# A state-space stage written as one straight pipeline over its sixteen chunks

**Profile.** The page is one execution under the profiler, slowest core; times in us unless marked ns, Lnnn a source line. Parts: engine busy times, 40 slices in busy tenths (PEclk is TensorE's granted clock), DMA queues, the critical chain, the costliest instruction groups (busy, mean ns, idle before and its releaser), DMA issues. The chain is left out here.

```text
span 9898.1 us, 146027 instructions
## 1 busy us (share of the span) xinstructions
PE 8393.6 (85%) x27182; PEld 4519.9 (46%) x27182; DVE 7765.6 (78%) x50227; ACT 5790.9 (59%) x36367; POOL 0.2 (0%) x4
## 2 busy tenths in 40 slices
PE   6879599636888888888888888888888888888887
PEld 5763344323444444444444444444444444444442
DVE  4543444558888888888888888888888888888884
ACT  2113155315666666666666666666666666666661
POOL 0000000000000000000000000000000000000000
PEclk8769699768999999999999999999999999999997
DMA  0000000000000000000000000000000000000000
GB/s 26 0 17 0 3 13 13 3 2 30 18 18 18 27 18 18 18 18 18 25 20 18 18 18 18 18 27 18 18 18 18 18 19 25 18 18 18 18 10 12
DMA packets 22069, 165.21 MB, mean 17 GB/s; under 512 B 5742, under 2 KB 10134, under 8 KB 12246
## 3 DMA queue, kind: packets, MB, share of 16 engines
q1 hardware_dynamic: 17803, 152.03, 4.0%
q10 hardware_dynamic: 3403, 4.59, 0.1%
HBM read 154.50 MB, written 2.11 MB: 16 GB/s over the span
## 5 line engine op out<-in xcount | busy, mean ns | idle before, releaser
L1869 PE MATMUL scan_carr<-top_constants 128*128 128x512 f32 x12288 | 5779.4, 606 | 0.0
L1869 PEld LDWEIGHTS scan_carr<-top_constants 128*128 128x128 f32 x12288 | 2179.1, 191 | 1959.4 <-issue 1959.4
L1865 PE MATMUL scan_carr<-scan_hist,top_constants 128*128 128x32 f32 x4096 | 836.8, 287 | 793.2 <-DVE scan_hist L2009 793.2
L1862 PEld LDWEIGHTS scan_carr<-top_constants 128*128 128x128 f32 x4096 | 778.4, 190 | 1048.7 <-issue 1048.7
L1865 PEld LDWEIGHTS scan_carr<-scan_hist,top_constants 128*128 128x128 f32 x4096 | 609.2, 188 | 1020.3 <-DVE scan_hist L2009 1020.3
L1910 ACT ACTIVATE scan_in_act<-scan_to_act 128x16 f32<-128x16 f32 x2048 | 344.1, 168 | 992.3 <-DVE scan_to_act L1978 992.3
L2009 DVE SCALAR_TENSOR_TENSOR scan_hist<-scan_rec,scan_ug 128x32 f32<-128x32 f32 x2048 | 394.2, 192 | 450.3 <-ACT scan_rec L1922 366.2
L1897 ACT ACTIVATE scan_to_dve<-scan_to_act 128x16 f32<-128x16 f32 x2048 | 344.1, 168 | 682.5 <-DVE scan_to_act L1963 682.5
L1862 PE MATMUL scan_carr<-top_constants 128*128 128x32 f32 x4096 | 623.6, 234 | 69.4 <-PEq L54 69.4
L1963 DVE TENSOR_TENSOR_SCAN scan_to_act<-scan_power 128x48 f32<-128x48 f32 x2048 | 547.5, 267 | 102.2
L1976 DVE TENSOR_TENSOR scan_pairs<-scan_to_dve,scan_units 128x32 f32<-128x32 f32 x4096 | 577.7, 183 | 0.0
(11 more groups left out here) (628 smaller groups left out, 13825.3 us busy)
## 6 DMA issues: line engine op xcount, KB each, us to landing
scan_rows<-recurrence_rows SPq DMA_DIRECT2D x64, 2048.0 KB, 7.2
l_packed<-in_L_attn SPq DMA_DIRECT2D x8, 774.5 KB, 4.3
top_constants<-in_constants SPq DMA_DIRECT2D x1, 2239.0 KB, 11.4
l0f_w<-in_L_ffn_W SPq DMA_DIRECT2D x1, 2048.0 KB
l0f_w<-in_L_ffn_W ACTq DMA_DIRECT2D x1, 2048.0 KB
mod_w<-in_L_wmod SPq DMA_DIRECT2D x4, 384.0 KB, 4.7
l0a_w_in<-in_L_attn_W_in SPq DMA_DIRECT2D x1, 1160.0 KB, 5.6
top_x<-in_x ACTq DMA_DIRECT2D x1, 1024.0 KB, 10.3
```

The lines of the kernel that those rows point to most:

```text
L1862: nc.tensor.matmul(carr[s % 2][:, 0:32], c.mean, c.eps32, start=True, stop=False)
L1865: nc.tensor.matmul(carr[s % 2][:, 0:32], c.mean, hist[b][:, r].rearrange("p c n -> p (c n)"), start=False, stop=True).then_inc(carrier, 1)
L1869: nc.tensor.matmul(carr[(s + 1) % 2][:], c.mean, c.square, start=True, stop=True)
```

**Timings so far.**

| what | before |
|---|---|
| time, median of 3 runs (lowest to highest) | 9890.75 us (9889.07 to 9893.27) |
| the profiled execution's own time; its span | 9899.94 us; 9898.1 us |
| mean granted TensorE clock over the span | 0.945 |
| TensorE, VectorE, ScalarE busy, share of the span | 85%, 78%, 59% |
| first and last instruction of the sixteen chunks | 91.6 us and 665.7 us from the span's start |

**Computes.**

```python
z = u @ W_in                      # x | B (16 heads x 64) | C (16 heads x 64) | dt (16)
x = silu(causal_conv4(x))         # done by the stage ahead of this one
delta = softplus(dt + delta_param);  a_bar = exp(-delta * abs(dt))
def step(h, inp):                 # one token, all heads
    a_t, x_t, b_t, c_t = inp
    h = a_t[:, :, None, None] * h + x_t[..., None] * b_t[:, :, None, :]
    return (h, einsum('bhds,bhs->bhd', h, c_t))
y = sigmoid(u @ W_gate) * y
y = y * rsqrt(mean(y * y, axis=-1, keepdims=True) + RMS_EPS) * norm_w
return y @ W_out                  # added to the residual, times a gate
```

**Change tried.** The hardware loop becomes a straight program for all sixteen chunks in one block, without a meeting of the engines between chunks; semaphores count on through all chunks. TensorE makes the projections of chunk i+1 between the scores of chunk i, and turns and projects out chunk i-1 in the same place. These results go through two PSUM tiles in turn (`ring`), in the order of the list `jobs`; ScalarE reads each one (gates with their exponential, B, C, keys, x, the turned y), except the output, which VectorE adds. Tiles in SBUF that two chunks need at once are doubled. The copies of the chunk's slices of `h` and `xc` are gone; the matmuls read the slices in place. The second part's PSUM tiles are kept, with the column sums and the carried-in part in one bank, and the own part and the state's update in another. The diff, with the removed lines (shown above) and unchanged helpers left out:

```diff
--- before.py
+++ after.py
@@ -341,266 +341,391 @@
+    A_JOBS = "g bt0 bt1 ct0 ct1 bk0 bk1 x".split()
+    jobs = [(n, 0) for n in A_JOBS]
+    for i in range(NT):
+        jobs += [("turn", i - 1), ("out", i - 1)] if i else []
+        jobs += [(n, i + 1) for n in A_JOBS] if i + 1 < NT else []
+    jobs += [("turn", NT - 1), ("out", NT - 1)]
+    place = {job: n for n, job in enumerate(jobs)}
+    reads = [{"g": 2, "out": 0}.get(n, 1) for n, i in jobs]
+    read_by_act = [sum(reads[:n + 1]) for n in range(len(jobs))]
...
+        bt, ct = [[st.sb(f"{n}{b}", P, 8, P) for b in range(2)] for n in "bt ct".split()]
+        bk = [st.sb(f"bk{b}", P, 8 * P) for b in range(2)]
+        xt, gt = [[st.sb(f"{n}{b}", P, HEADS * DH) for b in range(2)] for n in "xt gt".split()]
+        z, la = [[st.sb(f"{n}{b}", P, HEADS) for b in range(2)] for n in "z la".split()]
...
+        ring = [st.ps(f"ring{b}", P, CH) for b in range(2)]
+        p_row, p_sc = [[st.ps(f"p_{n}{b}", P, 4, P) for b in range(2)] for n in ("row", "sc")]
+        col_in, y_st = st.ps("col_in", P, CH), st.ps("y_st", P, CH)
+        p_col, p_in = col_in[:, 0:HEADS], col_in[:, 256:512]
+        p_y, p_st = y_st[:, 0:256], y_st[:, 256:512]
+        bank = lambda job: ring[place[job] % 2]
...
+                def free(job):
+                    n = place[job]
+                    if n >= 2:
+                        name, i = jobs[n - 2]
+                        if name == "out":
+                            pe.wait_ge(out_read, i + 1)
+                        else:
+                            pe.wait_ge(ring_read, read_by_act[n - 2])
+                def gates(i):
+                    free(("g", i))
+                    p = bank(("g", i))
+                    nc.tensor.matmul(p[:, 0:HEADS], h[:, i * P:(i + 1) * P], w_dt, start=True, stop=True)
+                    nc.tensor.matmul(p[:, 256:512], h[:, i * P:(i + 1) * P], w_gate, start=True, stop=True).then_inc(made, 1)
+                def turned_projection(name, w, k, i):
+                    free((name, i))
+                    for q in range(4):
+                        last = nc.tensor.matmul(bank((name, i))[:, q * P:(q + 1) * P], w[:, (4 * k + q) * P:(4 * k + q + 1) * P],
+                                                h[:, i * P:(i + 1) * P], start=True, stop=True)
+                    last.then_inc(made, 1)
...
+                def turn_y(i):
+                    free(("turn", i))
+                    pe.wait_ge(y_scaled, i + 1)
                     for k in range(2):
+                        last = nc.tensor.transpose(bank(("turn", i))[:, k * P:(k + 1) * P], y[:, k * P:(k + 1) * P], c.ident)
+                    last.then_inc(made, 1)
+                def project_out(i):
+                    free(("out", i))
+                    pe.wait_ge(ring_read, read_by_act[place[("turn", i)]])
                     for k in range(2):
+                        last = nc.tensor.matmul(bank(("out", i))[:, 0:P], w_out[:, k], yt[:, k], start=(k == 0), stop=(k == 1))
+                    last.then_inc(made, 1)
+                def rows_and_scores(i, q):
+                    n, b = 4 * i + q, i % 2
+                    if n >= 2:
+                        pe.wait_ge(diff_done, n - 1)
+                    for r in range(4):
+                        hd = head_at(q, r)
+                        last = nc.tensor.matmul(p_row[q % 2][:, r], la[b][:, hd:hd + 1].broadcast_to([P, P]), c.upto,
+                                                start=True, stop=True)
+                    last.then_inc(srow_done, 1)
+                    if n >= 2:
+                        pe.wait_ge(mix_done, n - 1)
+                    if q == 0:
+                        pe.wait_ge(ring_read, read_by_act[place[("ct1", i)]])
+                    for r in range(4):
+                        hd = head_at(q, r)
+                        rows = slice((hd % 2) * DS, (hd % 2 + 1) * DS)
+                        last = nc.tensor.matmul(p_sc[q % 2][:, r], bt[b][rows, hd // 2], ct[b][rows, hd // 2],
+                                                start=True, stop=True)
+                    last.then_inc(score_done, 1)
+                def own_part(i, q):
+                    pe.wait_ge(mix_done, 4 * i + q + 1)
+                    if q == 0:
+                        pe.wait_ge(ring_read, read_by_act[place[("x", i)]])
+                        if i:
+                            pe.wait_ge(carry_done, 4 * i)
+                    for r in range(4):
+                        hd = head_at(q, r)
+                        last = nc.tensor.matmul(p_y[:, hd * DH:(hd + 1) * DH], dec[:, 4 * q + r],
+                                                xt[i % 2][:, hd * DH:(hd + 1) * DH], start=True, stop=True)
+                    last.then_inc(own_done, 1)
...
+                for i in range(NT):
+                    b, more = i % 2, i + 1 < NT
+                    pe.wait_ge(la_ready, i + 1)
+                    if i:
+                        pe.wait_ge(carry_done, 4 * i - 3)
+                    nc.tensor.matmul(p_col, c.upto, la[b][:], start=True, stop=True).then_inc(scol_done, 1)
+                    rows_and_scores(i, 0)
+                    rows_and_scores(i, 1)
+                    if i:
+                        turn_y(i - 1)
+                    rows_and_scores(i, 2)
+                    if i:
+                        project_out(i - 1)
+                    own_part(i, 0)
+                    if more:
+                        gates(i + 1)
+                        turned_projection("bt0", w_b, 0, i + 1)
+                    rows_and_scores(i, 3)
+                    own_part(i, 1)
+                    if more:
+                        turned_projection("bt1", w_b, 1, i + 1)
+                        turned_projection("ct0", w_c, 0, i + 1)
+                        turned_projection("ct1", w_c, 1, i + 1)
+                    pe.wait_ge(scol_read, i + 1)
+                    if i:
+                        pe.wait_ge(state_ready, i)
+                    for pair in range(8):
+                        cols = slice(pair * 2 * DH, (pair + 1) * 2 * DH)
+                        last = nc.tensor.matmul(p_in[:, cols], ct[b][:, pair], state[:, cols], start=True, stop=True)
+                    last.then_inc(inter_done, 1)
+                    own_part(i, 2)
+                    own_part(i, 3)
+                    if more:
+                        key_projection("bk0", 0, i + 1)
+                        key_projection("bk1", 1, i + 1)
+                        turn_x(i + 1)
+                    pe.wait_ge(xw_ready, i + 1)
+                    pe.wait_ge(carry_done, 4 * i + 3)
+                    for pair in range(8):
+                        cols = slice(pair * 2 * DH, (pair + 1) * 2 * DH)
+                        last = nc.tensor.matmul(p_st[:, cols], bk[b][:, pair * P:(pair + 1) * P], xw[:, cols],
+                                                start=True, stop=True)
+                    last.then_inc(state_done, 1)
+                turn_y(NT - 1)
+                project_out(NT - 1)
...
+                def read(job):
+                    act.wait_ge(made, place[job] + 1)
+                    return bank(job)
+                def read_gates(i):
+                    p = read(("g", i))
+                    if i >= 2:
+                        act.wait_ge(normed, i - 1)
+                    nc.scalar.activation(gt[i % 2][:], p[:, 256:512], ACT.Exp, scale=-1.0).then_inc(ring_read, 1)
+                    nc.scalar.activation(z[i % 2][:], p[:, 0:HEADS], ACT.Copy).then_inc(ring_read, 1)
+                def read_turned(name, to, k, i):
+                    p = read((name, i))
+                    if i >= 2:
+                        act.wait_ge(score_done, 4 * (i - 1))
+                        act.wait_ge(inter_done, i - 1)
+                    nc.scalar.activation(to[i % 2][:, 4 * k:4 * k + 4].rearrange("p q n -> p (q n)"), p[:],
+                                         ACT.Copy).then_inc(ring_read, 1)
+                def read_key(name, k, i):
+                    p = read((name, i))
+                    if i >= 2:
+                        act.wait_ge(state_done, i - 1)
+                    nc.scalar.activation(bk[i % 2][:, k * CH:(k + 1) * CH], p[:], ACT.Copy).then_inc(ring_read, 1)
...
+                def read_y(i):
+                    p = read(("turn", i))
+                    if i:
+                        act.wait_ge(made, place[("out", i - 1)] + 1)
+                    nc.scalar.activation(yt[:].rearrange("p k n -> p (k n)"), p[:, 0:256], ACT.Copy).then_inc(ring_read, 1)
...
+                for i in range(NT):
+                    more = i + 1 < NT
+                    decays(i, 0)
+                    decays(i, 1)
+                    act.wait_ge(scol_read, i + 1)
+                    if i:
+                        act.wait_ge(carry_done, 4 * i)
+                    nc.scalar.activation(es[:], scol[:], ACT.Exp).then_inc(expd, 1)
+                    if i:
+                        read_y(i - 1)
```

(205 more changed lines are left out.)

154 lines of the change are left out of this document (7 added, 147 removed).

**Outcome.** Faster: a run takes 1.2% less time than it did.

The changed kernel takes 9765.51 us, the median of three runs (9761.17 to 9788.79), against 9890.75 us before: 125 us less. The ratio over all runs is 0.9881 with a 95% interval of 0.9868 to 0.9895, which is 118 us less, between 104 and 131; three runs, of which one lies 23 us above the median, do not tell it more closely. The forecast was 9764 us. The profiled execution took 9765.51 us, its span is 9763.9 us.

The account below looks back on a forecast made before the run. TensorE was taken to bound the state-space stage: 25.3 us a chunk at mean clock 0.92 gives 27.5, sixteen take 440, plus about 12 makes 452 against 579. Saving about 127 us, it predicted 9764 us, range 9725 to 9835.

Parts of the forecast that it names:

- TensorE bounds the stage, and a straight program lets it run through: State-space stage: TensorE, busy 30.1 of 36.2 us a chunk, bounds it; removing chunk and block borders means it seldom waits.
- 25.3 us of TensorE work a chunk at full clock: State-space stage: sum of TensorE's rows, scores, projections, carried-in and own parts, state update and other work per chunk, 25.3 us.
- the rest (gates, keys, transposes, output): TensorE's remaining work in each chunk, about 4.8 us, estimated from its columns at the projections' rate.
- A mean clock of 0.92: TensorE's mean granted clock in the stage rises from 0.75 to 0.92; thin matmuls may bring half clock for some microseconds.
- 27.5 us a chunk and 452 us for the stage: State-space stage: 25.3 us over the mean clock gives 27.5 a chunk, 440 for sixteen, plus about 12: 452 against 579.
- filling and draining: Start and end of the stage's sixteen-chunk pipeline, about 12 us on top of 440 us.
- The other side: Stage's clock averages below 0.70; at half clock throughout, 50.6 us a chunk, kernel about 10134 us; chance of slower 0.03.

**Why the prediction came out right.**

**The main cause.** The change is faster by 125 us because TensorE no longer stands idle while the engines meet between chunks and between the two blocks of a chunk. Its idle time in the stage fell from 95 to 5 us, 90 of the 122 us that the stage lost, and 78 of these 90 stood at the borders between chunks and between blocks; the other 32 us are the same matmuls at a higher granted clock, 0.81 instead of 0.75. With one meeting a chunk put back into the changed kernel alone, 89 of the 125 us were gone (9859.5 us); with all projections put behind the chunk's other work, but no meeting, only about 15 (9785.1 us). So placing the projections between the scores is the small part, and the crossing of the chunk's border the large one. The meeting that was put back took its time by another road than the one by which the change had gained it: 20 us more of idle time and 75 us more of busy time, as the clock went to 0.70, lower than in the kernel before. The split into idle time and clock is that of each pair of kernels and not a fixed price of a border.

**TensorE bounds the stage, and a straight program lets it run through.** This held. It was busy 30.1 of 36.2 us a chunk before, and is busy 446.8 of 451.8 us of the stage now. VectorE lost 3.7 us a chunk (19.8 to 16.1; about 3 were forecast), ScalarE gained 1.3 (7.3 to 8.5; 2 were forecast), and neither holds TensorE up for more than 0.6 us at a time.

**25.3 us of TensorE work a chunk at full clock.** This was too much by 1.9 us: a chunk that ran wholly at full clock took 23.36 us. Most of it, 1.2 us, is the rest (gates, keys, transposes, output), which was set at 4.8 us from its columns and took 3.6. About 1 us more lies in the part carried in by the state, the state's update and the own parts, where the forecast took the length of a group of matmuls for its price. The next group starts before such a length is over: the carried-in part has a length of 1.87 us, but the next group starts 1.70 us after it.

**A mean clock of 0.92.** This is the step that failed: it was 0.81. The forecast took the idle time at the borders for what ends the full clock, and held that without it the thin matmuls (16 and 32 columns) would bring half clock only for some microseconds; for the 0.92 itself it gave no working. But already before the change the clock fell in the thin matmuls ahead of the idle time: between 284 and 290 us TensorE was busy for all 6 us, and the mean clock was 0.71. After the change the thin matmuls brought half clock for as long as 27 us at a time, with TensorE busy throughout; in such a long fall it lasted through the rows and scores until the next chunk's gates and turned projections. That the falls start in the thin stretches or right behind them was shown by adding work: two matmuls of 512 columns a chunk in these stretches held the clock at 0.99 and made the kernel 44 us faster, although nobody reads their result. The same in dense stretches gave 0.93 and 17 us: there the clock still fell behind the thin matmuls, but mostly for some 3 us. Why these falls were shorter, and why rows and scores did not end the long ones, stays open.

**27.5 us a chunk and 452 us for the stage.** Measured are 27.75 and 451.8. The agreement is partly luck: the work was set 8% too high and the clock 14% too high, and the two errors go against each other. With the work as measured and the clock as forecast, the chunk would have been forecast at 25.4 us and the kernel near 9730. Nor is a chunk its work at full clock over the mean clock: 23.36 / 0.81 would be 28.8 us, and it took 27.75, as work at half clock takes less than twice as long (a group of rows or scores 2.0 us instead of 1.09). Two smaller terms were off as well: filling and draining took about 8 us (451.8 less sixteen times 27.75) and not 12, and the stage before was put at 579 us, while it takes 574.1 from its first to its last instruction. So the stage saved 122 us and not the 127 of the forecast.

**The other side: projections broken up between thin matmuls no longer raise the clock.** Half clock throughout did not come, as stretches of 53 us ran at full clock. But a mean of 0.70 was within reach, by another road: with a meeting in each chunk the clock fell at each border and the mean was 0.70, and when the filling matmuls were added to that, it was 0.70 again and the kernel took 9897.7 us, no faster than before the change.

The Trainium skill's page "TensorE: Matmul & The Clock Gate", section "What's actually happening", says that the clock is set by how busy TensorE has been of late, in two levels. The trace agrees on the levels, 0.50 and 1.00; but a TensorE that the profile calls busy 99% of the stage got 0.81 here, so the profile's busy share alone does not tell the granted clock. The same page, section "A second HAM failure mode: psum-queue depth-cycling", says of another kernel that its brief idle times between groups of matmuls, as they came often, made the clock swing between the two levels. The run with a meeting a chunk agrees: 1.54 us of idle time each, a fall from 1.00 to 0.50 at each, and a mean clock of 0.70.

**What to carry to other kernels.**

Where engines meet once per pass of a loop, count TensorE's idle time at the meeting and then look at the granted clock behind it: here meetings with 23 us of idle time in sum cost 89 us. Remove the meetings first; putting independent matmuls between dependent ones was worth far less, about 15 us, once the border was gone. When TensorE is busy and the clock still isn't full, look for stretches of matmuls with few columns. Adding dense matmuls there helped here: two a chunk made this kernel 44 us faster, but only after the idle borders were out. Whether the kernel's own dense matmuls, moved there, would do the same was not tried.

**What the runs showed of the hardware that was not expected.**

A busy TensorE can sit at half clock for 27 us: 12 us of that (397.2 to 409.5 us) were rows and scores of 128 columns and one pair of transposes, which did not bring the clock back, while behind the gates and one turned projection it was at 1.00. A meeting whose idle time is 1.54 us, right behind a state update of 32-column matmuls, brought the clock from 1.00 to 0.50, and it stayed there for 20 us in chunk after chunk. At half clock a group of rows or scores starts 2.0 us after the one before it, against 1.09 at full clock, so the work does not quite double.
